# The last third-factor sum: identity products and ScalarE copies replaced by VectorE additions

## The chip, the cores and the metric

The kernel runs on one core of a Trainium2 chip. The time is the device time of one execution in microseconds (us); of several runs the median is given. The core's engines are TensorE (PE; its weight loads are shown as PEld), VectorE (DVE), ScalarE (ACT), GpSimd (POOL) and SyncE (SP, which here only issues DMAs). Each runs its own queue of instructions in order and waits for the others by semaphores.

## The reference

x is 8 batches of 128 tokens with 512 features. Four blocks are added to it one after the other, each on the sum so far:

```python
x = x + L0(x, itok_B_0_7, ...)   # linear layer and gated low-rank experts
x = x + L1(x, ...)               # linear layer with quantized weights and a low-rank part
x = x + L2(x, ...)               # gate/up/down with F = 1376, each with a low-rank adapter of rank 16 chosen by batch
x = x + L3(x, ...)               # low-rank adapter alone
# L3:
Bx  = einsum('bni,bri->bnr', x, B[adapter_ids])
out = einsum('bnr,bor->bno', Bx, A[adapter_ids])   # scaling 1
```

Everything is float32. The change concerns only the last addition, x + L3(x), for the second half of the tokens: the product with A (called a3 in the kernel, the "third factor") and how its result comes into x.

## The kernel before

The running sum is y in SBUF: 128 partitions (features within a chunk), 4 chunks of features (KC = 4, called c on the way in and o on the way out), 1024 tokens. The tokens are worked in two halves of 512 (H). L0 and L1 come first; then for each half h a loop over 11 pieces of F does the gate, up and down products of L2. Large products are made of three passes with operands split into a high and a low part (L373 to L375). In the second half the end of the first half's work (down_lora, t_three, out_three, the output DMAs at L359) is woven in.

After the loop comes the part that matters here, for the second half alone. It is split once more into two pairs p of two batches (256 tokens each). Everything is in the order in which the code is written; no planner or pool moves it. On each engine's queue stand:

- TensorE: down_lora(1) (L581, 8 products of 128x256) finishes L2's result in PSUM. last_results then does, for p = 0 and 1, b3_pair over the four chunks (L590, x times B, sixteen 32x128 products per pair; each chunk waits for the chunk's sum in y by v_sum). After the first b3_pair stands wholes(0): two products of the identity matrix with y for chunks 0 and 2 (L625), which put y itself into PSUM. Then third(0) (L632): four products with a3, for chunks 0, 2, 1, 3; those of chunks 0 and 2 are added in PSUM on top of y, those of 1 and 3 start afresh. Then wholes(1) and third(1).
- VectorE: with_down (L1275) adds L2's result in PSUM to y, chunk by chunk, first for pair 0, then chunk 0 of pair 1; last_scaled(0) (L1280) takes the result of b3_pair(0) out of PSUM into tm; with_down for the other three chunks of pair 1; last_stacked(0) (L1286) makes td, the operand of third(0), from tm and its rounded copy t_hi; last_scaled(1); last_stacked(1). At its end two additions (L1302): y plus PSUM for chunks 1 and 3, one instruction of 128x512 for each pair.
- ScalarE: the rounded copies t_hi (L939, shown as the helper's line L726), one per pair; then for each pair one copy of 128x512 out of PSUM into y for chunks 0 and 2 (L943, also shown as L726), which hold the whole sum already; then the output DMA for chunks 0 and 2 of pair 1 (L945).
- SP: after the four outputs of the first half the output DMA of pair 0, chunks 0 and 2 (L364, waits for ScalarE's copy by a_out), of pair 0, chunks 1 and 3, and of pair 1, chunks 1 and 3 (L366, each waits for VectorE's addition by v_out). The program ends when all have landed.

A float32 product shows in the trace as two records, so two identity products are "x4". The semaphores: v_sum counts with_down's additions, s_t3 the end of a b3_pair, v_tm and a_th tm and t_hi, v_tl td, s_o3 the third-factor products (after chunks 0 and 2, and again after 1 and 3), v_out and a_out the finished outputs.

Of the kernel before, what the change touches and what calls it, by code (L numbers as in the profile page):

```python
# [17 lines left out]
ALU = mybir.AluOpType  # L18
# [7 lines left out]
P = 128  # L26
D = 512
KC = D // P
NB = 8
BT = 128  # L30
TOK = NB * BT
H = TOK // 2
# [15 lines left out]
GATE, UP, TDOWN, SPARE, DOWN = 0, 1, 2, 3, 4  # L48


def program(nc, t):
    with ExitStack() as ctx:
        cursor = [-(-nc.sbuf_base // 64) * 64]

        def sb(name, shape, dt=F32, at=None):
            n = 4
            for s in shape[1:]:
                n *= s
            if at is None and n >= 1024:
                cursor[0] = -(-cursor[0] // WHOLE) * WHOLE  # L60
            off = cursor[0] if at is None else at
            if at is None:
                cursor[0] += -(-n // 64) * 64
            return nc.alloc_sbuf_tensor_at(name, list(shape), dt, offset=off)

        def sem(name):
            return ctx.enter_context(nc.semaphore(name))

        ps = ctx.enter_context(nc.psum_tensor("ps", [P, 8, 512], F32))


        y = sb("y", [P, KC, TOK])
# [6 lines left out]
        ident = consts[:, 0:P]  # L79
# [107 lines left out]
        ld_sel, st_out = sem("ld_sel"), sem("st_out")  # L187
# [4 lines left out]
        s_ta, s_g, s_u, s_d, s_td, s_dn, s_t3, s_o3 = (  # L192
            sem(n) for n in ("s_ta", "s_g", "s_u", "s_d", "s_td", "s_dn", "s_t3", "s_o3"))
# [5 lines left out]
        v_chain, v_rs, v_low, v_w1n, v_dm, v_gate, v_y, v_yl, v_w0, v_b0, v_gh, v_q, v_w, v_w1t = (  # L199
            sem(n) for n in ("v_chain", "v_rs", "v_low", "v_w1n", "v_dm", "v_gate", "v_y", "v_yl", "v_w0", "v_b0",  # L200
                             "v_gh", "v_q", "v_w", "v_w1t"))
        v_step, a_step, a_n, a_low, v_own, v_idle, a_out = (
            sem(n) for n in ("v_step", "a_step", "a_n", "a_low", "v_own", "v_idle", "a_out"))
        a_z, v_z, a_td, v_sum, v_zero, v_yf, v_tu, a_tg, a_sel, s_sel, v_tm, v_tl, v_act, v_al, v_wg, v_wd, v_bl, v_out = (
            sem(n) for n in ("a_z", "v_z", "a_td", "v_sum", "v_zero", "v_yf", "v_tu", "a_tg", "a_sel", "s_sel", "v_tm", "v_tl", "v_act", "v_al", "v_wg", "v_wd", "v_bl", "v_out"))

# [9 lines left out]
        def half(h):  # L216
            return slice(h * H, (h + 1) * H)
# [10 lines left out]
        def _(sp):  # L228
# [96 lines left out]
            for h in range(2):  # L325
# [5 lines left out]
                for j in (1, 2):  # L331
                    n = n0 + j
# [7 lines left out]
                with sp.Fori(0, 3) as i:  # L340
                    for k in range(2):
                        n = n0 + 3 + k
# [4 lines left out]
                for j in (9, 10):  # L347
                    n = n0 + j
# [11 lines left out]
            for p in range(2):  # L360
                own = slice(H + p * 2 * BT, H + (p + 1) * 2 * BT)
                if p == 0:
                    sp.wait_ge(a_out, 1)
                    sp.dma_start(ov[:, 0:KC:2, own], y[:, 0:KC:2, own]).then_inc(st_out, 16)  # L364
                sp.wait_ge(v_out, KC + p + 1)
                sp.dma_start(ov[:, 1:KC:2, own], y[:, 1:KC:2, own]).then_inc(st_out, 16)  # L366
            sp.wait_ge(st_out, 16 * (KC + 4))

# [2 lines left out]
        def _(pe):  # L371
# [19 lines left out]
            for o in range(KC):  # L391
                nc.tensor.matmul(ps[:, o], lora1[:, 0, o * P:(o + 1) * P], lora1[:, 1],  # L392
                                 start=True, stop=True).then_inc(s_delta, 1)
# [191 lines left out]
            def b3_pair(c, p, v, banks, start, stop):  # L585

                for k in range(4):
                    b = 2 * p + k // 2
                    rows, cols = slice(k * 2 * R, (k + 1) * 2 * R), slice(b * BT, (b + 1) * BT)
                    last = nc.tensor.matmul(ps[rows, banks[p], cols],  # L590
                                            b3[:, c, b].rearrange("p g r -> p (g r)"), v[:, cols],
                                            start=start, stop=stop, skip_group_check=True,
                                            tile_position=(0, k * 2 * R))
                return last
# [20 lines left out]
            def out_room(p, o):  # L615
                return ps[:, out_banks[p][o % 2], o // 2 * 2 * BT:(o // 2 + 1) * 2 * BT]

            def last_results():

                pe.wait_ge(p_a3, 4)  # L620

                def wholes(p):
                    own = slice(H + p * 2 * BT, H + (p + 1) * 2 * BT)
                    for o in (0, 2):
                        nc.tensor.matmul(out_room(p, o), ident, y[:, o, own], start=(o == 0), stop=False,  # L625
                                         skip_group_check=True)

                def third(p):
                    cols = slice(p * 2 * BT, (p + 1) * 2 * BT)
                    pe.wait_ge(v_tl, 1 + p)  # L630
                    for o in (0, 2, 1, 3):
                        last = nc.tensor.matmul(out_room(p, o), a3[:, 2 + p, o * P:(o + 1) * P], td[:, cols],  # L632
                                                start=(o == 1), stop=True, skip_group_check=True)
                        if o >= 2:
                            last.then_inc(s_o3, 1)

                for p in range(2):
                    for c in range(KC):
                        pe.wait_ge(v_sum, KC * p + c + 1)
                        last = b3_pair(c, p, y[:, c, half(1)], ends, c == 0, c == KC - 1)  # L640
                    last.then_inc(s_t3, 1)
                    if p == 0:
                        wholes(0)
                third(0)
                wholes(1)
                third(1)

            def out_three(h, o, bank):
# [69 lines left out]
            pe.wait_ge(v_out, KC)  # L718
            down_lora(1)
            last_results()  # L720


        @block.scalar
        def _(act_e):
            def cast(out, in_):
                return nc.scalar.activation(out, in_, ACT.Copy)  # L726
# [209 lines left out]
            for p in range(2):  # L936
                cols = slice(p * 2 * BT, (p + 1) * 2 * BT)
                act_e.wait_ge(v_tm, 1 + p)
                cast(t_hi[:, cols], tm[:, cols]).then_inc(a_th, 1)  # L939
            for p, bank in enumerate((GATE, DOWN)):  # L940
                own = slice(H + p * 2 * BT, H + (p + 1) * 2 * BT)
                act_e.wait_ge(s_o3, KC + 2 * p + 1)
                cast(y[:, 0:KC:2, own], ps[:, bank].rearrange("p (o n) -> p o n", o=2)).then_inc(a_out, 1)  # L943
            act_e.wait_ge(a_out, 2)
            act_e.dma_start(t["out"].rearrange("(c p) n -> p c n", p=P)[:, 0:KC:2, H + 2 * BT:TOK],  # L945
                            y[:, 0:KC:2, H + 2 * BT:TOK]).then_inc(st_out, 16)


        @block.vector
        def _(dve):  # L950
# [8 lines left out]
            TT, TS = nc.vector.tensor_tensor, nc.vector.tensor_scalar  # L959
# [336 lines left out]
            last_scaled(1)  # L1296
            last_stacked(1)
            dve.wait_ge(v_sum, 2 * KC)
            for p, bank in enumerate((TDOWN, DOWN + 2)):
                own = slice(H + p * 2 * BT, H + (p + 1) * 2 * BT)  # L1300
                dve.wait_ge(s_o3, KC + 2 * p + 2)
                TT(y[:, 1:KC:2, own], y[:, 1:KC:2, own], ps[:, bank].rearrange("p (o n) -> p o n", o=2),  # L1302
                   ALU.add).then_inc(v_out, 1)


        @block.gpsimd
# [121 lines left out]
```

## Time and profile before

| | us |
|---|---|
| median of 3 runs | 285.58 (285.36 to 286.05) |
| profiled execution, its own time | 285.58 |
| its span, first to last instruction | 283.8 |
| TensorE busy | 278.7 (98%) |
| VectorE busy | 171.9 (61%) |
| ScalarE busy | 128.4 (45%) |

The median and the profiled execution agree. 1.8 us lie outside the span. The mean granted clock of TensorE is 0.997 of full speed. A busy TensorE isn't TensorE at its peak: matmuls are pipelined and their ends are modelled. For a change in the last few us the shares over the whole span say little, and the stretch from 273 us on has to be read by itself.

### The profile page before, as it was taken

How to read it: one execution, taken by the hardware profiler on the slowest of the kernel's cores; microseconds unless marked ns; L12 is line 12 of the kernel's file. 1: busy time of each engine (PE TensorE's matmuls, PEld its weight loads, DVE VectorE, ACT ScalarE, POOL GpSimd, SP SyncE). 2: the span in 40 equal slices, each digit the busy share in tenths (PEclk: the TensorE clock that was granted, in tenths of full speed). 3: DMA queues.
4: the chain of work that ended last, by engine and by line, in shares of the span. 5: the costliest groups of instructions: out<-in, count | busy, mean ns of one | idle time of the engine just before them, and what ended most of it. 6: DMA issues, size and time to landing. Idle time of an engine off the chain costs nothing.

```text
span 283.8 us, 4943 instructions
## 1 busy us (share of the span) xinstructions
PE 278.7 (98%) x1590; PEld 228.7 (81%) x1590; DVE 171.9 (61%) x293; ACT 128.4 (45%) x232; POOL 41.4 (15%) x37
## 2 busy tenths in 40 slices
PE   8999999999999999999999999999999999999994
PEld 3888888887888888888888888888888888888863
DVE  5999999889986543445533463656665543442154
ACT  2885997446665343234442251455233442232122
POOL 1200200049950000000000000008940000000000
PEclk9999999999999999999999999999999999999998
DMA  7964232223415434343336643136244244400004
GB/s 224 393 224 155 80 107 66 84 68 120 148 50 182 140 124 147 106 129 106 110 116 176 167 140 97 57 109 177 89 136 149 78 145 150 154 31 3 0 2 148
DMA packets 22699, 34.69 MB, mean 122 GB/s; under 512 B 2900, under 2 KB 14036, under 8 KB 22676
## 3 DMA queue, kind: packets, MB, share of 16 engines
q1 hardware_dynamic: 22260, 34.04, 38.2%
q10 hardware_dynamic: 416, 0.35, 0.4%
q8 instruction: 13, 0.21, 0.3%
q14 instruction: 10, 0.08, 0.1%
HBM read 32.29 MB, written 2.10 MB: 121 GB/s over the span
## 4 chain that ended last, share of the span: by engine, by line
PE 98%; DVE 0%; issue 0%
PE ps L373 27%; PE ps L374 27%; PE ps L375 27%; PE ps L523 4%; PE ps L402 3%; PE ps L556 2%; PE ps L392 1%; PE ps L384 1%; PE ps L590 1%; PE ps L581 1%; PE ps L481 1%; PE ps L625 1%; PE ps L455 1%; PE ps L493 1%; PE ps L492 1%; PE ps L632 0%
## 5 line engine op out<-in xcount | busy, mean ns | idle before, releaser
L373 PE MATMUL ps<-y_hi,wgu_hi 128*128 128x512 f32 x176 | 68.7, 391 | 0.0
L374 PE MATMUL ps<-y_lo,wgu_hi 128*128 128x512 f32 x176 | 68.7, 390 | 0.0
L375 PE MATMUL ps<-y_hi,wgu_lo 128*128 128x512 f32 x176 | 68.5, 389 | 0.0
L882 ACT ACTIVATE silu_g<-ps 128x512 f32<-128x512 f32 x22 | 13.1, 596 | 81.8 <-PE ps L523 81.7
L375 PEld LDWEIGHTS ps<-y_hi,wgu_lo 128*128 128x128 f32 x176 | 33.1, 188 | 6.9
L373 PEld LDWEIGHTS ps<-y_hi,wgu_hi 128*128 128x128 f32 x176 | 33.1, 188 | 6.8 <-issue 0.2
L374 PEld LDWEIGHTS ps<-y_lo,wgu_hi 128*128 128x128 f32 x176 | 33.1, 188 | 6.5
L373 PE MATMUL ps<-act_hi,wd_hi 128*128 128x512 f32 x88 | 34.8, 396 | 0.0
L374 PE MATMUL ps<-act_lo,wd_hi 128*128 128x512 f32 x88 | 34.5, 392 | 0.0
L375 PE MATMUL ps<-act_hi,wd_lo 128*128 128x512 f32 x88 | 34.3, 390 | 0.0
L962 DVE TENSOR_TENSOR wgu_lo<-wgu,wgu_hi 128x1024 fp32r<-128x1024 f32 x22 | 27.2, 1236 | 5.6 <-ACT wgu_hi L726 5.6
L1344 POOL CAST bd<-bdr 128x512 fp32r<-128x512 f32 x4 | 3.6, 892 | 140.7 <-DMA bdr<-bd_dram 140.5
L726 ACT ACTIVATE wgu_hi<-wgu 128x1024 fp32r<-128x1024 f32 x22 | 23.0, 1047 | 0.1
L1179 DVE TENSOR_TENSOR act_a<-silu_g,ps 128x512 f32<-128x512 f32 x12 | 8.2, 687 | 24.1 <-PE ps L523 12.1
L1162 DVE SCALAR_TENSOR_TENSOR bl<-bl,consts,blr 128x512 fp32r<-128x512 f32 x22 | 19.9, 904 | 0.0
L375 PEld LDWEIGHTS ps<-act_hi,wd_lo 128*128 128x128 f32 x88 | 16.5, 188 | 3.6
L373 PEld LDWEIGHTS ps<-act_hi,wd_hi 128*128 128x128 f32 x88 | 16.6, 189 | 3.5 <-issue 0.6
L962 DVE TENSOR_TENSOR wd_lo<-wd,wd_hi 128x512 fp32r<-128x512 f32 x22 | 15.6, 707 | 5.4 <-ACT wd_hi L726 5.4
L374 PEld LDWEIGHTS ps<-act_lo,wd_hi 128*128 128x128 f32 x88 | 16.6, 189 | 2.7
L741 ACT ACTIVATE w1q<-w1q,cbt 128x512 f32<-128x512 f32 x24 | 16.0, 719 | 4.5 <-DVE w1q L1057 4.5
L726 ACT ACTIVATE act_hi<-act_a 128x512 fp32r<-128x512 f32 x12 | 7.6, 632 | 23.1 <-DVE act_a L1179 23.1
L1179 DVE TENSOR_TENSOR act_b<-silu_g,ps 128x512 f32<-128x512 f32 x6 | 4.1, 686 | 22.7 <-ACT silu_g L882 11.5
(153 smaller groups left out, 451.6 us busy)
## 6 DMA issues: line engine op xcount, KB each, us to landing
wgu<-wgu_dram SPq DMA_DIRECT2D x22, 512.0 KB, 3.5
blr<-bgu_dram SPq DMA_DIRECT2D x88, 64.0 KB
wd<-wd_dram SPq DMA_DIRECT2D x22, 256.0 KB, 3.8
y<-x_dram SPq DMA_DIRECT2D x4, 512.0 KB, 6.7
out_dram<-y SPq DMA_DIRECT2D x7, 256.0 KB, 3.3
w<-w_dram SPq DMA_DIRECT2D x2, 512.0 KB, 6.3
w_room<-w_dram SPq DMA_DIRECT2D x2, 512.0 KB, 8.3
bdr<-bd_dram SPq DMA_DIRECT2D x8, 128.0 KB
```

What stands on the lines that cost most here:

```text
L373: nc.tensor.matmul(out, w_hi, r_hi, start=start, stop=False, skip_group_check=True)
L374: nc.tensor.matmul(out, w_hi, r_lo, start=False, stop=False, skip_group_check=True)
L375: return nc.tensor.matmul(out, w_lo, r_hi, start=False, stop=stop, skip_group_check=True)
L402: last = nc.tensor.matmul(out, y[:, c, b * BT:(b + 1) * BT], aw[:, c], start=(c == 0), stop=(c == KC - 1))
L523: last = nc.tensor.matmul(ps[:, bank, p * 2 * BT:(p + 1) * 2 * BT], bl[:, s, p, which], tt[:, h, p * 2 * BT:(p + 1) * 2 * BT], start=False ...
L556: last = nc.tensor.matmul(ps[row:row + R, TDOWN, cols], adr[:, HB * h + b, j], act[j][:, cols], start=(j == 0), stop=(j == NJ - 1), skip_g ...
L726: return nc.scalar.activation(out, in_, ACT.Copy)
L741: nc.scalar.activation(w1q[:, o], w1q[:, o], ACT.Identity, bias=step[:, k - 1:k]).then_inc(a_step, 1)
L882: nc.scalar.activation(silu_g[:, s], ps[:, GATE], ACT.Silu).then_inc(a_silu, 1)
L962: return TT(out, whole, hi.bitcast(F32), ALU.subtract)
L1162: nc.vector.scalar_tensor_tensor(whole, whole.bitcast(F32), minus_b_lo, blr[:, s].rearrange("p a u f -> p (a u f)"), ALU.mult, ALU.add).th ...
L1179: TT(act[j], silu_g[:, s], ps[:, UP], ALU.mult).then_inc(v_act, 1)
```

## The change

TensorE no longer multiplies y by the identity: wholes is gone, and the third-factor products of chunks 0 and 2 start their PSUM bank afresh. ScalarE's two copies from PSUM to y are gone. VectorE instead does four additions, y plus PSUM, for each pair first chunks 0 and 2, then 1 and 3. The semaphore a_out is gone; the output DMAs, the same four on the same queues in the same order, wait for v_out at 5, 6, 7 and 8. The whole of it:

```diff
             for p in range(2):
                 own = slice(H + p * 2 * BT, H + (p + 1) * 2 * BT)
                 if p == 0:
-                    sp.wait_ge(a_out, 1)
+                    sp.wait_ge(v_out, KC + 1)
                     sp.dma_start(ov[:, 0:KC:2, own], y[:, 0:KC:2, own]).then_inc(st_out, 16)
-                sp.wait_ge(v_out, KC + p + 1)
+                sp.wait_ge(v_out, KC + 2 * p + 2)
                 sp.dma_start(ov[:, 1:KC:2, own], y[:, 1:KC:2, own]).then_inc(st_out, 16)
...
-                def wholes(p):
-                    own = slice(H + p * 2 * BT, H + (p + 1) * 2 * BT)
-                    for o in (0, 2):
-                        nc.tensor.matmul(out_room(p, o), ident, y[:, o, own], start=(o == 0), stop=False,
-                                         skip_group_check=True)
-
                 def third(p):
                     cols = slice(p * 2 * BT, (p + 1) * 2 * BT)
                     pe.wait_ge(v_tl, 1 + p)
                     for o in (0, 2, 1, 3):
                         last = nc.tensor.matmul(out_room(p, o), a3[:, 2 + p, o * P:(o + 1) * P], td[:, cols],
-                                                start=(o == 1), stop=True, skip_group_check=True)
+                                                start=(o < 2), stop=True, skip_group_check=True)
                         if o >= 2:
                             last.then_inc(s_o3, 1)
...
                     last.then_inc(s_t3, 1)
-                    if p == 0:
-                        wholes(0)
                 third(0)
-                wholes(1)
                 third(1)
...
-            for p, bank in enumerate((GATE, DOWN)):
-                own = slice(H + p * 2 * BT, H + (p + 1) * 2 * BT)
-                act_e.wait_ge(s_o3, KC + 2 * p + 1)
-                cast(y[:, 0:KC:2, own], ps[:, bank].rearrange("p (o n) -> p o n", o=2)).then_inc(a_out, 1)
-            act_e.wait_ge(a_out, 2)
-            act_e.dma_start(t["out"].rearrange("(c p) n -> p c n", p=P)[:, 0:KC:2, H + 2 * BT:TOK],
-                            y[:, 0:KC:2, H + 2 * BT:TOK]).then_inc(st_out, 16)
+            own = slice(H + 2 * BT, TOK)
+            act_e.wait_ge(v_out, KC + 3)
+            act_e.dma_start(t["out"].rearrange("(c p) n -> p c n", p=P)[:, 0:KC:2, own],
+                            y[:, 0:KC:2, own]).then_inc(st_out, 16)
...
             dve.wait_ge(v_sum, 2 * KC)
-            for p, bank in enumerate((TDOWN, DOWN + 2)):
+            for p in range(2):
                 own = slice(H + p * 2 * BT, H + (p + 1) * 2 * BT)
-                dve.wait_ge(s_o3, KC + 2 * p + 2)
-                TT(y[:, 1:KC:2, own], y[:, 1:KC:2, own], ps[:, bank].rearrange("p (o n) -> p o n", o=2),
-                   ALU.add).then_inc(v_out, 1)
+                for odd in range(2):
+                    dve.wait_ge(s_o3, KC + 2 * p + odd + 1)
+                    TT(y[:, odd:KC:2, own], y[:, odd:KC:2, own],
+                       ps[:, ((GATE, TDOWN), (DOWN, DOWN + 2))[p][odd]].rearrange("p (o n) -> p o n", o=2),
+                       ALU.add).then_inc(v_out, 1)
```

TensorE's queue at the end of the program, before (L581 down_lora, L590 b3_pair, L625 the identity products, L632 the third factor; ps is PSUM):

```order
L375 MATMUL ps<-act_hi,wd_lo 128x512
L581 MATMUL ps<-td,bd 128x256 x8
L590 MATMUL ps<-y,b_111 32x128 x16
L625 MATMUL ps<-y,consts 128x256 x2
L590 MATMUL ps<-y,b_111 32x128 x16
L632 MATMUL ps<-td,a_107 128x256 x4
L625 MATMUL ps<-y,consts 128x256 x2
L632 MATMUL ps<-td,a_107 128x256 x4
```

The same place after; the third factor's line is now L626:

```order
L374 MATMUL ps<-act_lo,wd_hi 128x512
L375 MATMUL ps<-act_hi,wd_lo 128x512
L581 MATMUL ps<-td,bd 128x256 x8
L590 MATMUL ps<-y,b_111 32x128 x32
L626 MATMUL ps<-td,a_107 128x256 x8
```

The four identity products are gone from between the b3_pair groups and from between the two third-factor groups; nothing else has moved there.

VectorE's queue at the end, before (L1275 with_down, L1280 last_scaled, L1286 last_stacked, L1302 the last additions):

```order
L1275 TENSOR_TENSOR y<-y,ps 128x256 x5
L1280 SCALAR_TENSOR_TENSOR tm<-ps,consts 128x256
L1275 TENSOR_TENSOR y<-y,ps 128x256 x3
L1286 SCALAR_TENSOR_TENSOR td<-t_hi,consts,tm 128x256
L1280 SCALAR_TENSOR_TENSOR tm<-ps,consts 128x256
L1286 SCALAR_TENSOR_TENSOR td<-t_hi,consts,tm 128x256
L1302 TENSOR_TENSOR y<-y,ps 128x2x256 x2
```

And after, where the same functions have lines 12 or 11 lower:

```order
L1263 TENSOR_TENSOR y<-y,ps 128x256 x5
L1268 SCALAR_TENSOR_TENSOR tm<-ps,consts 128x256
L1263 TENSOR_TENSOR y<-y,ps 128x256 x3
L1274 SCALAR_TENSOR_TENSOR td<-t_hi,consts,tm 128x256
L1268 SCALAR_TENSOR_TENSOR tm<-ps,consts 128x256
L1274 SCALAR_TENSOR_TENSOR td<-t_hi,consts,tm 128x256
L1291 TENSOR_TENSOR y<-y,ps 128x2x256 x4
```

All four additions stand behind both last_stacked; before, the two copies of ScalarE stood on another queue, behind the second t_hi.

## Rows read from the trace of the kernel before

**Rows 1.** The page: span, busy times, and the whole span's chain by engine

```profile
span 283.8 us, 4943 instructions
PE 98%; DVE 0%; issue 0%
```

**Rows 2.** Chain of waits, from 275.75 us on: start, duration, what

```profile
275.75 1.06 PE ps L625 x4
...
277.82 0.67 PE ps L632 x4
278.49 0.86 PE ps L625 x4
279.36 0.72 PE ps L632 x4
...
280.10 0.69 DVE y L1302
```

**Rows 3.** Timeline of VectorE: start, duration, instruction, [idle before it, who ended it]

```profile
274.86 0.74 DVE L1275 TENSOR_TENSOR y<-y,ps 128x256 f32<-128x256 f32 x2
...
275.81 0.42 DVE L1280 SCALAR_TENSOR_TENSOR tm<-ps,consts 128x256 f32<-128x256 f32 x1 [0.22 <-PE ps L590]
...
276.81 0.41 DVE L1275 TENSOR_TENSOR y<-y,ps 128x256 f32<-128x256 f32 x1
277.15 0.48 DVE L1286 SCALAR_TENSOR_TENSOR td<-t_hi,consts,tm 128x256 fp32r<-128x256 f32 x1
...
277.89 0.42 DVE L1280 SCALAR_TENSOR_TENSOR tm<-ps,consts 128x256 f32<-128x256 f32 x1 [0.26 <-PE ps L590]
...
278.79 0.48 DVE L1286 SCALAR_TENSOR_TENSOR td<-t_hi,consts,tm 128x256 fp32r<-128x256 f32 x1 [0.48 <-ACT t_hi L726]
279.19 0.68 DVE L1302 TENSOR_TENSOR y<-y,ps 128x512 f32<-128x512 f32 x1
```

**Rows 4.** Timeline of TensorE's weight loads (PEld) and products (PE)

```profile
275.32 0.16 PEld L590 LDWEIGHTS ps<-y,b 128*32 128x32 f32 x8 [0.17 <-DVE y L1275]
275.32 0.42 PE L590 MATMUL ps<-y,b 128*32 128x128 f32 x8
...
276.74 0.81 PEld L590 LDWEIGHTS ps<-y,b 128*32 128x32 f32 x32 [0.33 <-DVE y L1275]
...
279.33 0.53 PEld L632 LDWEIGHTS ps<-td,a 128*128 128x128 f32 x4 [0.38 <-DVE td L1286]
```

**Rows 5.** Timeline of ScalarE and of the DMA issues (SPq, ACTq)

```profile
278.67 0.58 ACT L726 ACTIVATE y<-ps 128x512 f32<-128x512 f32 x1
279.27 0.39 SPq L364 DMA_DIRECT2D out_dram<-y  x1
...
279.90 1.29 SPq L366 DMA_DIRECT2D out_dram<-y  x2
280.50 0.41 ACTq L945 DMA_DIRECT2D out_dram<-y  x1
280.82 0.37 SPq L366 DMA_DIRECT2D out_dram<-y  x1
```

**Rows 6.** Windows: length, busy PE/PEld/DVE/ACT/POOL, PE clock, DMA share, GB/s

```profile
279.20:280.19 0.99, 0.86 (x5) 0.53 (x4) 0.76 (x3) 0.36 (x2) 0.00 (x0) 1.00 0.00 1
280.19:281.60 1.41, 0.00 (x0) 0.00 (x0) 0.60 (x1) 0.28 (x1) 0.00 (x0) 1.00 1.06 376
281.60:283.00 1.40, 0.00 (x0) 0.00 (x0) 0.00 (x0) 0.00 (x0) 0.00 (x0) 0.72 1.05 369
```

**Rows 7.** DMA from 283.0 us to the end

```profile
DMA packets 5, 0.00 MB, mean 1 GB/s; under 512 B 4, under 2 KB 5, under 8 KB 5
```

**Rows 8.** Issue to landing: of L364, then of L366's two

```profile
DMA to landing us min/median/max: 2.1/2.1/2.1
...
DMA to landing us min/median/max: 2.2/2.4/2.6
```

**Rows 9.** Timeline of VectorE earlier: four such additions in a row

```profile
174.34 2.48 DVE L1153 TENSOR_TENSOR y<-y,ps 128x512 f32<-128x512 f32 x4 [4.06 <-PE ps L581]
```

More of the change, by code:

```diff
@@ L201, in program @@
                              "v_gh", "v_q", "v_w", "v_w1t"))
-        v_step, a_step, a_n, a_low, v_own, v_idle, a_out = (
-            sem(n) for n in ("v_step", "a_step", "a_n", "a_low", "v_own", "v_idle", "a_out"))
+        v_step, a_step, a_n, a_low, v_own, v_idle = (
+            sem(n) for n in ("v_step", "a_step", "a_n", "a_low", "v_own", "v_idle"))
         a_z, v_z, a_td, v_sum, v_zero, v_yf, v_tu, a_tg, a_sel, s_sel, v_tm, v_tl, v_act, v_al, v_wg, v_wd, v_bl, v_out = (
```

## The prediction

> **What bounds the kernel now.** I read the page first: one core, a span of 283.8 us, and a chain that is TensorE for 98% of it [rows 1]. The change lies only in the last 9 us, so the page's averages decide nothing; I went to the chain of waits at its end [rows 2]. It shows the two pairs of identity products (L625) as 1.06 and 0.86 us of TensorE, 1.92 us in all, then the last third-factor products (L632) to 280.08, one VectorE add (L1302) to 280.79, and after that about 3 us without any engine. Whether those 1.92 us are work that something waits for is not told by the chain, since it stays on an engine as long as that is busy. So next come the timelines of VectorE [rows 3], of TensorE's weight loads and products [rows 4], and of ScalarE and the queues [rows 5], and last the windows of the DMA after the last add [rows 6, 7].
>
> They show a different limit from the one that the chain names. VectorE runs from 273.85 nearly without a gap: with_down, last_scaled and last_stacked, each giving TensorE its next operand. The second third(1) of TensorE starts at 279.33 after 0.38 us of idle that ends with td from L1286 [rows 4]; the identity products of that pair fill time in which TensorE has to wait for td anyway. Behind it come the four 256 KB output transfers. They are issued at 279.27, 279.90, 280.50 and 280.82 [rows 5]. The first packets run at 280.2 (hardly 1 GB/s before 280.19) and the last five begin after 283.0, with 376 and 369 GB/s and a DMA share over 1.0 in the two stretches between [rows 6, 7]. So 1.05 MB take 2.8 us back to back (0.70 us a transfer), the last lands at 283.4 (of the landing times 2.2 and 2.6 us of L366 I give it the longer one, since it is behind two others in line) [rows 8], and the span ends at 283.8. **The end is set by when the first output block is issued**, plus 0.93 us to the first packet, plus 2.8 us of transfers, as long as every later block is issued before its turn comes.
>
> **The change part by part.**
>
> *Identity products of the first pair (wholes(0)), 1.06 us of TensorE.* They stand between b3_pair of the first and of the second pair. b3_pair(1) needs v_sum 5 to 8. Its last group needs the add that starts at 276.81 and takes 0.41, so 277.22 [rows 3]. How fast it then goes with no queue in front of it is shown by the first pair: the add of its fourth chunk starts at 274.86 [rows 3] and ends at 275.27, the weight loads start at 275.32, the products end at 275.74 [rows 4], and L1280 starts at 275.81 [rows 3]: 0.54 us from the end of the add to the start of last_scaled. For the second pair it is 277.89 - 277.22 = 0.67 us, because its weight loads (32 from 276.74 to 277.55) start late behind the identity products. Without these, last_scaled(1) starts at 277.22 + 0.54 = 277.76. Gain 0.13 us. The bounds are 0 (the order of VectorE alone rules) and 0.26, when L1280 would stand right behind last_stacked(0), which ends at 277.63. I take 0.13, from the nearest pattern. Nothing before moves: the adds of with_down(1..3, 1) stand behind last_scaled(0), which waits for b3_pair(0), and that is ahead of everything removed.
>
> *Identity products of the second pair (wholes(1)), 0.86 us.* They lie between third(0) and third(1), and third(1) waits for td until 279.27. Gain 0: what is late next is td, by VectorE's last_scaled, ScalarE's cast and last_stacked. These move up by the same 0.13 us. Third(0) itself starts at 277.82 [rows 2], after last_stacked(0) ends at 277.63 [rows 3]; that doesn't move.
>
> *ScalarE's two copies out of PSUM (0.58 us for the first) go.* The first ran at 278.67 to 279.25, at the same time as last_stacked(1) on VectorE. It let the first block be issued at 279.27, before VectorE was free. Nothing on ScalarE is queued behind these copies but its own DMA issue, so taking them off gives no time back. The issue of the third block there now waits for VectorE.
>
> *VectorE gets four adds of 128x512 for two.* They stand behind last_stacked(1) on its queue (the order rows show this), although third(0) has its products ready from 278.5. L1286 takes 0.48, and the add after it starts 0.08 before its end (279.19 against 279.27) [rows 3]. Four such adds in a row took 2.48 us earlier in this kernel [rows 9], so one every 0.60 us and the last 0.68. From 279.19 - 0.13 = 279.06 the adds end at 279.74, 280.34, 280.94 and 281.54. The products for the second pair are ready by 280.08 - 0.13 = 279.95, before the third add starts at 280.26, so no wait for TensorE is left. With 0.03 us from end to issue (280.79 to 280.82) the issues are at 279.77, 280.37, 280.97 and 281.57, instead of 279.27, 279.90, 280.50 and 280.82.
>
> *DMAs.* The same four transfers with the same bytes, three on SP's queue and one on ScalarE's, in the same order. Packets of the first start at 279.77 + 0.93 = 280.70, so the fourth's turn comes at 280.70 + 3 x 0.70 = 282.80. Its own issue allows it from 281.57 + 0.93 = 282.50, so it is never awaited (0.30 us in hand). The transfers end 0.50 us later than before, whatever the 0.75 us by which the last issue is later.
>
> **Sum:** first issue +0.63 for the displaced copy, -0.13 for the shorter wait of the second pair: +0.50 us. Span 283.8 to 284.3, and the profiled execution's own 285.58 (1.8 outside the span), which is also the median of the three runs, to 286.1. That is +0.18%. Bounds of this case: without the 0.13, 286.2; with 0.26, 286.0 (285.95).
>
> **A rule against the change.** ScalarE's copy at 278.67 runs beside VectorE's L1286 [rows 3, 5]: two engines empty PSUM at the same time. The Trainium skill, TensorEngine Tiling (Array Packing), section PSUM Bottleneck, advises using both ScalarE and VectorE to empty PSUM. By that rule the change is for the worse in engine time, by two adds (1.20 us) on one queue; my sum lets only the delay of the first of them through, since the transfers cover the rest. The trace agrees with the rule in that both run at once here.
>
> **The rivals.**
>
> *A. Slower: the last issue sets the end, not the first.* If a transfer isn't waiting in line but takes its 2.6 us from issue to landing as the last one does now, the end is 281.57 + 2.6 = 284.2 against 283.4: +0.75 us, 286.3. With no overlap between adds (0.69 each) and nothing gained on TensorE the four adds end at 281.95, the last issue is 281.98, +1.16 us, 286.7. It decides once the time from issue to packets is over 1.23 us, or the adds together run 0.30 us later than I say. For it speaks that the slack is only 0.30 us; against it that the DMA is full from 280.2 to 283.0 and the first block landed 2.1 us after its issue [rows 6, 8], so part of the last one's 2.6 us is queueing. The Trainium skill, DMA: Bandwidth & Descriptors, section on where the 2 us goes, gives a transfer 2.0 us plus its bytes over 436e3 us, an estimate of 2.6 us for 256 KB, nearly all of it after the last byte; by that rule this rival is the result. The trace disagrees in part: about 0.93 us pass before the first packet and some 0.4 behind the last.
>
> *B. Nearly no change.* The last transfer, issued alone and late, lands like the quickest, 2.1 us after issue: 283.7 against 283.4, +0.3, 285.9; with a few tenths more won on TensorE 285.6. For it: the quick landing of the first block. Against it: 1.05 MB still have to pass at the same rate.
>
> *C. Faster: the 1.92 us of TensorE come off the end as the chain of waits has them.* Less two more adds of 0.60 us that is -0.72 us, 284.9. For it only the chain [rows 2]. Against it the 0.38 us that TensorE waited for td [rows 4] in spite of the products, and the last with_down, which ends at 277.22 and doesn't move.
>
> **How the numbers follow.** The forecast 0.60 (285.9 to 286.3), A 0.20, B 0.15, C 0.05. What a measurement can tell from no change is 0.3%, 0.86 us, so up to 286.44 is the same: the forecast, B, and the lower part of A, against which I set runs of the forecast that measure high (the three runs spread over 0.7 us). Faster 0.05, same 0.75, slower 0.20. The range takes in A to its upper bound and B below: 285.4 to 286.7.
>
> **What would show it right or wrong.** In the profile of the changed kernel: L1280's second row 0.13 us earlier against the last with_down; four adds 0.60 us apart and the first behind last_stacked(1); TensorE done with third(1) before the third add starts; a first output issue near 279.8; full DMA for 2.8 us; last landing near 283.9. Wrong would be: a hole in the DMA's full stretch before the fourth transfer (A), a first issue at or before 279.3 (B or C), or td's second row more than 0.3 us earlier (C).

## The result and the profile after

The changed kernel takes 286.09 us (median of 22 runs, 285.50 to 286.62), against 285.58 for 22 runs of the kernel before (284.74 to 286.12). The ratio is 1.002, with a 95% interval of 1.0013 to 1.0027: 0.5 us slower, 0.4 to 0.8 us by the interval. That is a real difference, but within the 0.3% that the prediction counts as no change. The one profiled execution took 286.49 us at a span of 284.7.

0.35 us of that span are no part of the change. The first product of down_lora(1), L581, which stands ahead of everything that was edited, starts at 273.62 here. In the profile of before it started at 273.27 (start, duration, instruction):

```profile
273.27 1.18 PE L581 MATMUL ps<-td,bd 128*128 128x256 f32 x8
```

So from here on times are counted from the start of L581 where two kernels are compared, and called "behind down_lora". On that clock the span ended at 10.54 before and ends at 11.06 now: +0.52 us, the same as the medians say.

The end of the chain of waits of the changed kernel (start, duration, what):

```profile
273.62 1.18 PE ps L581 x8
274.81 1.33 PE ps L590 x32
...
276.97 1.13 PE ps L590 x24
...
278.13 0.43 DVE tm L1268
...
278.59 0.42 ACT t_hi L717
...
279.44 1.28 DVE y L1291 x2
```

Where [rows 2] had TensorE to 280.08, the chain now leaves TensorE at 278.1 and goes on through last_scaled, ScalarE's cast and the additions. What the identity products covered is now seen as waiting for VectorE and ScalarE.

VectorE's timeline (last column: idle before, and who ended it), to be read beside [rows 3]:

```profile
277.50 0.48 DVE L1274 SCALAR_TENSOR_TENSOR td<-t_hi,consts,tm 128x256 fp32r<-128x256 f32 x1
278.13 0.42 DVE L1268 SCALAR_TENSOR_TENSOR tm<-ps,consts 128x256 f32<-128x256 f32 x1 [0.15 <-PE ps L590]
279.04 0.48 DVE L1274 SCALAR_TENSOR_TENSOR td<-t_hi,consts,tm 128x256 fp32r<-128x256 f32 x1 [0.48 <-ACT t_hi L717]
279.44 2.47 DVE L1291 TENSOR_TENSOR y<-y,ps 128x512 f32<-128x512 f32 x4
```

The second L1268 starts 4.51 behind down_lora, before 4.62; the second L1274 at 5.42, before 5.52. Then four additions run without a gap in 2.47 us. TensorE's weight loads:

```profile
277.63 0.16 PEld L590 LDWEIGHTS ps<-y,b 128*32 128x32 f32 x8 [0.17 <-DVE y L1263]
278.03 0.54 PEld L626 LDWEIGHTS ps<-td,a 128*128 128x128 f32 x4 [0.24 <-DVE td L1274]
279.57 0.54 PEld L626 LDWEIGHTS ps<-td,a 128*128 128x128 f32 x4 [1.01 <-DVE td L1274]
```

The idle time before the last third(1) is 1.01 us, where it was 0.38 [rows 4]: wholes(1)'s time has become waiting for the same td. The issues of the output:

```profile
280.15 0.39 SPq L364 DMA_DIRECT2D out_dram<-y  x1
280.74 1.57 SPq L366 DMA_DIRECT2D out_dram<-y  x2
281.35 0.41 ACTq L933 DMA_DIRECT2D out_dram<-y  x1
281.94 0.37 SPq L366 DMA_DIRECT2D out_dram<-y  x1
```

Behind down_lora they come at 6.53, 7.12, 7.73 and 8.32; before at 6.00, 6.63, 7.23 and 7.55 [rows 5]. The first is 0.53 us later, the last 0.77, and the end moved like the first. The windows over the transfers (as in rows 6: length, busy time of each engine, granted clock, DMA share, GB/s):

```profile
280.20:281.06 0.86, 0.12 (x1) 0.00 (x0) 0.86 (x2) 0.00 (x0) 0.00 (x0) 1.00 0.00 1
281.06:282.50 1.44, 0.00 (x0) 0.00 (x0) 0.85 (x2) 0.00 (x0) 0.00 (x0) 0.95 1.06 374
282.50:283.90 1.40, 0.00 (x0) 0.00 (x0) 0.00 (x0) 0.00 (x0) 0.00 (x0) 0.50 1.03 364
```

The DMA is full for 2.8 us again and no block is awaited.

### The profile page after: what moved, and what is told of

Its sections match the earlier page's. It is cut to its first block, busy times and chain, and to the rows that moved or that the text cites. A ratio compares the mean times of both kernels' runs of the same rounds, so it can differ in the third digit from the quotient of the medians.

```text
span 284.7 us, 4927 instructions
## 1 busy us (share of the span) xinstructions
PE 277.6 (98%) x1582; PEld 227.1 (80%) x1582; DVE 173.3 (61%) x295; ACT 127.3 (45%) x230; POOL 41.0 (14%) x37
## 4 chain that ended last, share of the span: by engine, by line
PE 97%; DVE 1%; issue 0%; DVEq 0%; ACT 0%
PE ps L373 27%; PE ps L374 27%; PE ps L375 27%; PE ps L523 4%; PE ps L402 3%; PE ps L556 2%; PE ps L392 1%; PE ps L384 1%; PE ps L590 1%; PE ps L581 1%; PE ps L481 1%; DVE y L1291 1%; PE ps L455 1%; PE ps L493 1%; PE ps L492 1%; PE ps L599 0%
```

## The experiments

Theory 1 says that the first output issue sets the end, since the four transfers stand in one line behind it. Rival A says that the last issue does. Rival C says that TensorE's 1.92 us come off the end. Since the span of one execution moves by up to a microsecond for reasons ahead of this stretch (last section), each run is read twice: the ratio of the times to the kernel before on the same chip, and the end of the span behind down_lora, where before has 10.54. The columns "first" and "last" are the first and the last output issue behind down_lora.

| kernel | ratio of times, 95% interval | first | last | span end | against before |
|---|---|---|---|---|---|
| before | | 6.00 | 7.55 | 10.54 | |
| changed | 1.0020, 1.0013 to 1.0027 | 6.53 | 8.32 | 11.06 | +0.52 |
| changed, products kept | 1.0016, 1.0003 to 1.0029 | 6.64 | 8.43 | 11.18 | +0.64 |
| before, products gone | 0.9996, 0.9984 to 1.0008 | 5.88 | 7.44 | 10.42 | -0.12 |
| first issue later | 1.0028, 1.0014 to 1.0041 | 6.68 | 7.63 | 11.28 | +0.74 |
| last issue later, 1 addition | 1.0006, 0.9998 to 1.0015 | 6.00 | 7.88 | 10.55 | +0.01 |
| last issue later, 4 additions | 1.0036, 1.0023 to 1.0049 | 6.01 | 8.90 | 11.37 | +0.83 |
| pair 1 alone changed | 1.0006, 0.9996 to 1.0015 | 6.00 | 7.92 | 10.55 | +0.01 |
| pair 0 alone changed | 1.0023, 0.9994 to 1.0053 | 6.52 | 7.71 | 11.10 | +0.56 |
| first addition ahead | 1.0009, 0.9996 to 1.0022 | 5.74 | 8.01 | 10.64 | +0.10 |
| first block in two | 1.0003, 0.9992 to 1.0015 | 5.79 | 7.55 | 10.62 | +0.08 |
| mixture | 1.0004, 0.9995 to 1.0013 | 5.73 | 7.64 | 10.57 | +0.03 |
| odd chunks first | 1.0003, 0.9991 to 1.0015 | 5.80 | 7.72 | 10.62 | +0.08 |

An interval of a ratio is 0.2 to 0.4 us wide to either side (0.8 for pair 0 alone), so most single ratios can't tell these kernels apart. The last column comes from one trace of each kernel. Three kernels whose first issue stands at 6.00 (before, last issue later by one addition, pair 1 alone changed) end at 10.54, 10.55 and 10.55, and every difference in the last column lies within the interval of its ratio. How far a second trace of the same kernel would differ wasn't measured.

**What the products are worth.** To the changed kernel the identity products were given back, used by nothing (the definition of wholes, back as before, is left out here):

```diff
                     last.then_inc(s_t3, 1)
+                    if p == 0:
+                        wholes(0)
                 third(0)
+                wholes(1)
                 third(1)
```

> The changed kernel with the four identity products put back on TensorE, where nothing uses them (the third factor's products overwrite them); VectorE still makes all four additions. Theory 1 (the first output issue sets the end): the second last_scaled goes back to about 4.62 us behind the start of down_lora (4.51 in the changed kernel, 4.62 before), the first issue comes 0.1 us later than in the changed kernel, and the time is +0.6 us against before (the changed kernel: +0.5). The rival that the products are worth their 1.92 us of TensorE: +2.4 us. The rival that they are worth nothing: +0.5, with last_scaled at 4.5.

And from the kernel before they were taken alone (left out here: the definition of wholes, gone, and the third factor's start flag, which becomes o < 2):

```diff
-                    if p == 0:
-                        wholes(0)
                 third(0)
-                wholes(1)
                 third(1)
```

> The kernel before without the identity products, with ScalarE's two copies and VectorE's two additions as before. Left out: x and the first three blocks in the output of chunks 0 and 2 of the second half of the tokens, which holds the third factor's product alone. Theory 1: the second last_scaled and everything behind it 0.11 us earlier, so -0.1 us against before; with the changed kernel's +0.5 the move of the copies to VectorE alone would be worth 0.6 us. Rival (the chain's 1.92 us come off the end): -1.9 us.

Both moved the end by 0.12 us, in the direction foreseen (11.06 to 11.18, and 10.54 to 10.42). VectorE's and ScalarE's rows of the second, the kernel before without the products:

```profile
278.00 0.42 DVE L1271 SCALAR_TENSOR_TENSOR tm<-ps,consts 128x256 f32<-128x256 f32 x1 [0.15 <-PE ps L590]
...
278.78 0.58 ACT L717 ACTIVATE y<-ps 128x512 f32<-128x512 f32 x1
```

down_lora started at 273.50 there, so L1271 stands at 4.50, as in the changed kernel; the rest of 1.92 us was covered. Rival C is out. Moving the copies to VectorE costs 0.64 us by the same two comparisons (10.54 to 11.18, and 10.42 to 11.06).

**Which issue sets the end.** First the first issue was delayed alone:

```diff
                     sp.wait_ge(a_out, 1)
+                    sp.wait_ge(v_out, KC + 1)
                     sp.dma_start(ov[:, 0:KC:2, own], y[:, 0:KC:2, own]).then_inc(st_out, 16)
```

> The kernel before, in which SyncE issues the first output block only when VectorE's addition of the second block is done too (first issue from 279.27 to 279.90, second right behind at 280.29); the third and the last issue stay at 280.50 and 280.82. Theory 1: everything that is transferred moves by 0.63 us, +0.6 us against before. Rival A (the last issue sets the end, which does not move): 0.0 us.

The end moved by 0.74, with the last issue as early as 7.63. The first issue moved by 0.68, not 0.63, and where the second transfer sets in the rate dips. GB/s of this kernel in slices of 0.1 us, the first slice at 280.32, 6.6 behind down_lora:

```profile
GB/s 0 0 0 0 0 0 0 0 0 10 276 369 379 369 256 328 389 379 379 389 399 369 379 399 389 379 379 369 379 410 369 369 399 379 399 379 379 348 93 0
```

Then the last issue was delayed, by additions into scratch ahead of VectorE's last one, once by one and once by four (there the range is 1 to 5; the edit shown adds one):

```diff
                 dve.wait_ge(s_o3, KC + 2 * p + 2)
+                if p == 1:
+                    for k in range(1, 2):
+                        TT(act[k][:, 0:256], act[0][:, 0:256], act[0][:, 0:256], ALU.add)
```

> The kernel before with one more addition of 128x256 on VectorE, into scratch, ahead of its last addition: the last issue comes 0.33 us later (280.82 to 281.15), the first three stay. Theory 1: the last transfer's turn comes at 282.3 and its own issue allows it at 281.15 + 0.93 = 282.08, so 0.0 us against before. Rival A (2.6 us from the last issue to the end, whatever the line): +0.33 us.

> As the run before it, with four such additions: the last issue comes 1.33 us later (282.15). Theory 1: its own issue allows the last transfer at 283.08, 0.78 us behind its turn, so +0.8 us against before, with a hole in the transfers. Rival A: +1.33 us. Both agree that it is slower; the size tells.

0.33 us of delay cost 0.01, 1.35 us cost 0.83. The same slices of both, each from 6.6 behind its down_lora:

```profile
GB/s 0 0 0 205 379 389 369 410 379 358 400 379 369 410 369 389 410 349 379 410 379 399 399 359 348 430 358 399 399 369 256 41 0 0 0 0 0 0 0 0
```

```profile
GB/s 0 0 0 205 379 379 379 389 389 369 400 379 369 399 379 369 420 359 369 410 369 379 420 297 62 0 0 0 0 0 0 10 287 369 389 399 358 399 328 82
```

In the first the line runs from its fourth slice on without a gap and ends 9.7 behind down_lora, as before (283.0 [rows 7] less 273.27); in the second it runs dry for 0.6 us, and the last transfer starts some 0.9 us behind its own issue (8.90). Rival A holds only from that point on. Its fixed 2.6 us from issue to landing don't hold either. The two transfers of L366, of which the last is one, took up to 2.6 us before [rows 8]; with the last issued one addition later they took:

```profile
DMA to landing us min/median/max: 2.2/2.2/2.3
```

What the last one loses by its later issue it no longer waits in line.

**Which pair's edit costs.** Each pair's part of the change was made alone. For pair 1, at TensorE, ScalarE and VectorE (the start flag of its third-factor products and the counts that the two output queues wait for follow and are left out):

```diff
-                wholes(1)
                 third(1)
...
-            for p, bank in enumerate((GATE, DOWN)):
+            for p, bank in enumerate((GATE,)):
...
+                if p == 1:
+                    dve.wait_ge(s_o3, KC + 3)
+                    TT(y[:, 0:KC:2, own], y[:, 0:KC:2, own], ps[:, DOWN].rearrange("p (o n) -> p o n", o=2),
+                       ALU.add).then_inc(v_out, 1)
```

> Only the second pair's part of the change: its identity products and ScalarE's copy go and VectorE makes the addition of chunks 0 and 2 of pair 1; pair 0 stays as before. Times are counted from the start of down_lora. The earlier runs showed the end of the transfers to be the latest of: the first issue + 0.93 + 2.8 us, the second + 0.93 + 2.1, the third + 0.93 + 1.4, the last + 0.93 + 0.7 (theory 1 made whole). Here first and second issue stay at 6.00 and 6.63, the third comes at 7.3 and the last at 7.9 (before 7.23 and 7.55), so all the later terms are smaller than the first (9.73): 0.0 us against before. Rival A (the last issue sets the end): +0.35 us.

For pair 0 likewise, with GATE and p == 0, wholes(0) gone and wholes(1) kept:

> Only the first pair's part of the change: its identity products and ScalarE's copy go and VectorE makes both additions of pair 0; pair 1 has its identity products and ScalarE's copy as before. Theory 1: td of pair 1 0.12 us earlier, first issue at 6.53 behind the start of down_lora instead of 6.00, the whole of the change: +0.5 us against before, though the last issue comes at about 7.7 only, 0.6 us earlier than in the changed kernel (8.32). Rival A: +0.2 us.

Pair 1's part costs 0.01 us although it delays the last issue by 0.37. The second last_stacked (L1285) stays where it was, 5.53 behind down_lora (273.55 there), though wholes(1) is gone:

```profile
279.08 0.48 DVE L1285 SCALAR_TENSOR_TENSOR td<-t_hi,consts,tm 128x256 fp32r<-128x256 f32 x1 [0.48 <-ACT t_hi L725]
```

Pair 0's part costs 0.56, all of the change, and has the second last_scaled at 4.50: the gain from the missing identity products lies in pair 0's part. The issues of the latter kernel, whose down_lora starts at 273.12:

```profile
279.64 0.39 SPq L364 DMA_DIRECT2D out_dram<-y  x1
280.24 0.47 ACTq L943 DMA_DIRECT2D out_dram<-y  x1
280.24 0.97 SPq L366 DMA_DIRECT2D out_dram<-y  x2
```

**Attempts to have the first block earlier.** In the changed kernel the first addition was put into the gap in which VectorE waits for ScalarE's cast (with_third(p, odd) is one of the four additions with its wait, made a function):

```diff
             last_scaled(1)
+            with_third(0, 0)
             last_stacked(1)
+            with_third(0, 1)
+            with_third(1, 0)
+            with_third(1, 1)
```

> The changed kernel with VectorE's first addition (pair 0, chunks 0 and 2) ahead of last_stacked(1), in the gap of 0.48 us in which VectorE waits for ScalarE's rounded copy; the other three behind. Theory 1: the first issue comes about 0.8 us earlier than in the changed kernel, while td of pair 1 comes 0.1 us later; second issue about 280.0, third 280.6, last 281.2 on the clock of the profile of before; the transfers then have one hole of 0.3 us behind the first and end near 283.0: 0.0 us against before, -0.5 against the changed kernel. Rival A (the last issue sets the end): last issue 0.4 us later than before, so +0.4 us against before, and -0.35 against the changed kernel.

In the kernel before, ScalarE's first copy and its DMA were cut in two:

```diff
-                cast(y[:, 0:KC:2, own], ps[:, bank].rearrange("p (o n) -> p o n", o=2)).then_inc(a_out, 1)
+                if p == 0:
+                    for o in (0, 2):
+                        cast(y[:, o, own], ps[:, bank, o // 2 * 2 * BT:(o // 2 + 1) * 2 * BT]).then_inc(a_out, 1)
```

> The kernel before with the first output block in two: ScalarE copies chunk 0 and chunk 2 of pair 0 by an instruction of 128x256 each, and SyncE issues a DMA of 128 KB behind each, so the first issue comes at about 279.12 instead of 279.27, the others stay but for one more issue of 0.4 us. Theory 1: -0.15 us against before. Rival A: 0.0. A further rival (a fifth DMA has a fixed cost on the queues): +0.1 or more.

The mixture is the first of these with the identity products and ScalarE's copy for pair 1:

```diff
                 third(0)
+                wholes(1)
                 third(1)
...
+            act_e.wait_ge(s_o3, KC + 3)
+            cast(y[:, 0:KC:2, own], ps[:, DOWN].rearrange("p (o n) -> p o n", o=2)).then_inc(a_out, 1)
```

> A mixture of both kernels: no identity products for pair 0, whose first addition stands on VectorE ahead of last_stacked(1) and its second behind it; for pair 1 the identity products (in the time in which TensorE waits for td) and ScalarE's copy as before. Theory 1: first issue at about 278.9, second, third and last as before (279.9, 280.5, 280.8); after the first transfer a hole of 0.3 us, end at 282.93 against 283.0: -0.1 us against before. Rival A: 0.0 us. If an empty line costs more than the hole itself: above 0.

And the last keeps all of before, but makes the third-factor products of pair 0 in the order 1, 3, 0, 2 and lets VectorE's addition of them come first and be issued first (the order and the waits on the other queues are left out here):

```diff
             last_scaled(1)
-            last_stacked(1)
             dve.wait_ge(v_sum, 2 * KC)
             for p, bank in enumerate((TDOWN, DOWN + 2)):
+                if p == 1:
+                    last_stacked(1)
```

> The kernel before with VectorE's addition for pair 0 (chunks 1 and 3, whose third-factor products are now made first) ahead of last_stacked(1), in the gap in which VectorE waits for ScalarE's cast, and issued first; ScalarE's copy as before, issued second. Theory 1 made whole: first issue at 5.74 behind the start of down_lora, second at 6.0 to 6.15, td 0.1 us later, third at 7.33, last at 7.65; the terms are 9.47, 9.18, 9.66 and 9.28, so the transfers end at 9.66 against 9.73: -0.1 us against before, with a short hole in front of the third transfer. If each hole costs more than its length (the earlier runs had 0.05 to 0.1 us of it) 0.0 us. Rival A: +0.1 us.

All four brought the first issue forward, to 5.73 to 5.80, and none came out ahead of the kernel before. Against the changed kernel the first won 0.42 of the 0.5 us foreseen; the split and the last one ended 0.08 us later than before where 0.15 and 0.1 less had been foreseen, and the mixture at +0.03 against -0.1. The slices of the split and of the last kernel, again from 6.6 behind down_lora:

```profile
GB/s 174 358 430 277 72 174 348 410 297 82 92 358 379 369 369 379 358 338 359 410 369 389 389 389 348 410 379 379 389 389 389 215 21 0 0 0 0 0 0 0
```

```profile
GB/s 0 195 389 389 358 369 399 369 359 410 379 369 410 369 348 134 0 143 287 369 369 389 399 369 359 410 369 399 389 369 399 205 21 0 0 0 0 0 0 0
```

The line starts 0.2 us sooner and then runs dry or nearly so: between the halves and behind them in one, before the third transfer in the other. What was won at the front is lost in the holes.

So "the first issue" is too short a rule. The rule that fits the runs better takes the latest of four terms: the first issue + 0.93 + 2.8 us, the second + 0.93 + 2.1, the third + 0.93 + 1.4, the last + 0.93 + 0.7; and 0.81 from there to the end of the span (10.54 - 9.73 in the kernel before, which so fits by construction). For the kernel before that is 9.73, 9.66, 9.56 and 9.18, so only 0.07 us were to be had by an earlier first block. With each kernel's own issues it gives 11.07, 11.18, 10.42, 11.22, 10.54, 11.34, 10.54 and 11.06 for the first eight kernels of the table behind the row of before, all within 0.06 of what was measured, and for the four with an earlier first block 10.57 (by the second issue, at 6.73), 10.48 (by the issue of the second block of 256 KB, at 6.64), 10.56 (second, at 6.72) and 10.53 (third, at 7.39); these end 0.07, 0.14, 0.01 and 0.09 us later than that. What this remainder is wasn't shown. It doesn't grow with the hole: the kernel whose line was dry for 0.6 us ends 0.03 us later than the rule. The rule was made after eight of the eleven kernels and was a forecast for three: it held for the two with one pair's part (0.0 and +0.5 foreseen, +0.01 and +0.56 measured) and missed for "odd chunks first" (-0.1 foreseen, +0.08 measured). No version beats the kernel before.

## Why the prediction was right, and where it was not

- **Products of pair 0, gain 0.13 us.** Measured 0.11 at last_scaled(1), 0.10 at last_stacked(1) and, by both experiments, 0.12 at the end; pair 0's part alone shows it, pair 1's alone doesn't. The pattern of the first pair (0.54 us from the add to last_scaled) was the right row to read.
- **Products of pair 1, gain 0.** Right: 0.63 us more idle time ahead of third(1), and with pair 1's part alone td at 5.53 as before (5.52).
- **Four additions 0.60 us apart.** 2.47 us against 2.48. The third addition found its products ready, as said.
- **First issue +0.50 us.** Measured +0.53. The last issue was foreseen 0.75 us later and came 0.77 later.
- **Transfers that cover the rest.** Right: full for 2.8 us, and the end moved by 0.52 while the last issue moved by 0.77. The single added delay of 0.33 us that cost 0.01, and pair 1's part that cost 0.01, show the cover itself. By the terms above the changed kernel has 0.31 us in hand at the last transfer, where 0.30 was foreseen.
- **The sum,** +0.5 us and 286.1, against +0.52 in the trace and 286.09.
- **Rival A** has its mechanism, but only once the last issue is more than about 0.5 us later than in the kernel before. Its 2.6 us from issue to landing [rows 8] held waiting in line: with the last issue 0.33 us later both transfers of L366 took 2.3 us at most, and 0.01 us came through. By the Trainium skill, DMA: Bandwidth & Descriptors, section Anatomy of one DMA, one transfer takes 2.0 us plus its bytes over 436e3 us, an estimate of 2.6 us; the page took this fit on DMAs issued by GpSimd, and these are issued by SyncE and ScalarE. Added to the last issue it would have let the 0.33 us through. **Rival B** had +0.3 us; the interval begins at 0.4 and the trace has +0.52, with the line full for 2.8 us. **Rival C** was refuted by taking the products alone away, 0.12 us and not 1.92.
- **Two engines on PSUM** (the Trainium skill, TensorEngine Tiling (Array Packing), PSUM Bottleneck): the advice to use both engines agrees with this case in its sign, as the change is slower. Of the two additions that VectorE took over, 1.20 us, one displaced the first block and its 0.63 us came through; the other, of pair 1, cost 0.01.
- **What was missed.** The prediction said that VectorE runs nearly without a gap. [rows 3] have three gaps in that stretch, 0.22, 0.26 and 0.48 us, ended by TensorE and by ScalarE; td of pair 1 hangs on all three engines in turn. It also called the end a matter of the first issue alone, with the other blocks "before their turn". True of both kernels compared, but in the kernel before the second and third block are only 0.07 and 0.17 us from setting the end themselves. It changed nothing in the forecast, but with the price of the holes it made my expectations of the four kernels with an earlier first block too hopeful, by 0.10 to 0.23 us. I also took the profiled span as a base without allowing for a shift ahead of the change: "last landing near 283.9" reads 284.2 in the trace, of which 0.35 is that shift.

## What to carry to other kernels

At the end of a kernel that writes several large blocks, ask for each output block when it is issued and how much, itself included, is still to be transferred from there on: the latest of these sums set the end here, to within 0.06 us where the blocks stood in line. Moving pair 0's sum to VectorE delayed the first block by 0.63 us and cost 0.64 at the end; the same move for pair 1 cost 0.01. A chain of waits that lies on a busy engine doesn't tell what its instructions are worth: look whether the next wait on that engine ends with someone else's result. Here 1.92 us of the chain were worth 0.12.

## What the runs showed of the hardware

An output DMA of 256 KB had its first packets some 0.9 us after its issue: on SyncE's queue 0.93 in the kernel before, and on ScalarE's 0.9 in the last kernel of the table, where the line was dry (issue at 7.39, packets again from 8.3). Blocks in line followed each other at 364 to 376 GB/s over the two windows of the kernel before and of the changed one. Kernels whose line ran dry ended 0.01 to 0.14 us later than the rule from their issues has it.

The same instructions ahead of the change reached down_lora between 272.89 and 273.88 us in thirteen profiled kernels. The difference arises in the first 10 us. TensorE's first rows in the fastest and in the slowest (one added addition, and the mixture):

```profile
4.74 3.67 PE L392 MATMUL ps<-lora 128*128 128x512 f32 x8 [0.20 <-DMA lora<-lora_dram]
```

```profile
4.99 4.67 PE L392 MATMUL ps<-lora 128*128 128x512 f32 x8 [0.21 <-DMA lora<-lora_dram]
```

The same eight records take 3.67 and 4.67 us, with a granted clock of 1.00 in the windows of both from 3 to 9 us, and the following products start at 8.25 and 9.50. That is 1.25 us apart and more than covers the 0.99 us by which the two differ at down_lora. The extra time is in the first three of the eight: read one by one they start at 4.99, 5.98, 6.83 and 7.35 in the slow kernel and 0.43 us apart from there on; in the fast one they start at 4.74, 5.24 and 5.67 and go on 0.43 us apart. Why the first ones take up to twice as long wasn't followed up and stays open; it is of the size of the spread between runs (284.74 to 286.12 for the kernel before), and it is the reason why a change of this size has to be read from a point behind it.
